# Unsplit float32 operands in the first attention's scores and in the second attention's weighting of its values

## What was changed

In the first attention the turned queries and keys are copied as float32 and not split, so a head's scores are one float32 matmul of 128 columns in place of an fp32r one of 256 columns and one of 128. One head group's scores then fill one bank of PSUM, and units use two banks in turn. VectorE adds the mask in one pass, where it had two adds; it no longer makes the low parts of q and k, and it takes over the scaled copy of k from ScalarE.

In the second attention the turned probabilities and the values are kept in float32. A head's values are weighted by one float32 matmul of 16 columns in place of an fp32r one of 32 columns and one of 16. The copy of the turned probabilities is shared: ScalarE copies the first four heads, VectorE the other four. VectorE normalizes straight from PSUM, without the two instructions that added two partial sums.

```diff
@@ first attention, TensorE
             def score(i, u):
-                pe.wait_ge(s.kT_split, primed(i, UNITS, u + 1))
-                pe.wait_ge(s.qT_split, primed(i, UNITS, u + 1))
-                pe.wait_ge(s.masked, primed(i, UNITS, u))
+                pe.wait_ge(s.kT_copied, primed(i, UNITS, u + 1))
+                pe.wait_ge(s.qT_copied, primed(i, UNITS, u + 1))
                 for h in range(QUAD):
-                    pe.matmul(SCORES[:, h], qT[0][:, h], kT_both[:], start=True, stop=False)
-                    last = pe.matmul(SCORES[:, h, 0], qT[1][:, h], kT[0], start=False, stop=True)
+                    last = pe.matmul(SCORES[:, u % 2, h], qT[:, h], kT[:], start=True, stop=True)
                 last.then_inc(s.scored, 1)
@@ first attention, ScalarE
             def read_turned(i, u):
                 act.wait_ge(s.q_turned, nth(i, UNITS, u + 1))
-                act.activation(qT[0][:], B_QT.rearrange("p (h t) -> p h t", h=QUAD), ACT.Copy).then_inc(s.qT_hi, 1)
-                act.wait_ge(s.k_turned, nth(i, UNITS, u + 1))
-                act.activation(kT[0], B_KT, ACT.Copy, scale=kq_w[:]).then_inc(s.kT_hi, 1)
+                if not (isinstance(u, int) and isinstance(i, int) and u == 0 and i == 0):
+                    act.wait_ge(s.scored, nth(i, UNITS, u))
+                act.activation(qT[:], B_QT.rearrange("p (h t) -> p h t", h=QUAD), ACT.Copy).then_inc(s.qT_copied, 1)
@@ first attention, VectorE
             def read_turned(i, u):
-                dve.wait_ge(s.qT_hi, nth(i, UNITS, u + 1))
-                dve.tensor_tensor(qT[1][:], B_QT.rearrange("p (h t) -> p h t", h=QUAD), f32(qT[0][:]),
-                                  ALU.subtract).then_inc(s.qT_split, 1)
-                dve.wait_ge(s.kT_hi, nth(i, UNITS, u + 1))
-                dve.scalar_tensor_tensor(out=kT[1], in0=B_KT, scalar=kq_w[:], in1=f32(kT[0]),
-                                         op0=ALU.mult, op1=ALU.subtract).then_inc(s.kT_split, 1)
+                dve.wait_ge(s.k_turned, nth(i, UNITS, u + 1))
+                dve.tensor_scalar(kT[:], B_KT, kq_w[:], None, ALU.mult).then_inc(s.kT_copied, 1)
...
-                dve.tensor_tensor(probs[:], SCORES[:, :, 0], mask[:].unsqueeze(1).to_broadcast([P, QUAD, P]),
-                                  ALU.add).then_inc(s.half_masked, 1)
-                dve.wait_ge(s.half_masked, nth(i, UNITS, u + 1))
-                dve.tensor_tensor(probs[:], SCORES[:, :, 1], probs[:], ALU.add).then_inc(s.masked, 1)
+                dve.tensor_tensor(probs[:], SCORES[:, u % 2], mask[:].unsqueeze(1).to_broadcast([P, QUAD, P]),
+                                  ALU.add).then_inc(s.masked, 1)
@@ second attention, TensorE
             def weigh_v(c, b):
                 pe.wait_ge(s.oT_split, primed(c, NB, b))
                 for h in range(HEADS):
                     if h % QUAD == 0:
-                        pe.wait_ge(s.pT_split, primed(c, 2 * NB, 2 * b + h // QUAD + 1))
-
-                    first = (c + b // NB) * (4 * HD) + (h // QUAD) * (2 * HD)
-                    pe.matmul(O[:, 2 * h * HD:2 * (h + 1) * HD], pT[0][:, h], v_flat[:, b % NB, bass.ds(first, 2 * HD)],
-                              start=True, stop=False)
-                    last = pe.matmul(O[:, 2 * h * HD:(2 * h + 1) * HD], pT[1][:, h], v_flat[:, b % NB, bass.ds(first, HD)],
-                                     start=False, stop=True)
+                        pe.wait_ge(pT_copied[h // QUAD], primed(c, NB, b + 1))
+
+                    first = (c + b // NB) * (2 * HD) + (h // QUAD) * HD
+                    last = pe.matmul(O[:, h * HD:(h + 1) * HD], pT[:, h], v[:, b % NB, bass.ds(first, HD)],
+                                     start=True, stop=True)
                 last.then_inc(s.o_made, 1)
@@ second attention, ScalarE
-                for j in range(2):
-                    act.wait_ge(s.p_turned, nth(c, 2 * NB, 2 * b + j + 1))
-                    act.activation(pT[0][:, QUAD * j:QUAD * (j + 1)], PT[:, j].rearrange("p (h q) -> p h q", q=P),
-                                   ACT.Copy).then_inc(s.pT_hi, 1)
+                act.wait_ge(s.p_turned, nth(c, 2 * NB, 2 * b + 1))
+                act.wait_ge(s.o_made, nth(c, NB, b))
+                act.activation(pT[:, 0:QUAD], PT[:, 0].rearrange("p (h q) -> p h q", q=P),
+                               ACT.Copy).then_inc(s.pT_low_copied, 1)
@@ second attention, VectorE
-                for j in range(2):
-                    dve.wait_ge(s.pT_hi, nth(c, 2 * NB, 2 * b + j + 1))
-                    dve.tensor_tensor(pT[1][:, QUAD * j:QUAD * (j + 1)], PT[:, j].rearrange("p (h q) -> p h q", q=P),
-                                      f32(pT[0][:, QUAD * j:QUAD * (j + 1)]), ALU.subtract).then_inc(s.pT_split, 1)
+                dve.wait_ge(s.p_turned, nth(c, 2 * NB, 2 * b + 2))
+                dve.wait_ge(s.o_made, nth(c, NB, b))
+                dve.tensor_copy(pT[:, QUAD:], PT[:, 1].rearrange("p (h q) -> p h q", q=P)).then_inc(s.pT_high_copied, 1)
...
                 dve.wait_ge(s.o_made, nth(c, NB, b + 1))
-                dve.tensor_copy(o_sum[:], o_parts[:, :, 1, :]).then_inc(s.summed, 1)
-                dve.wait_ge(s.summed, nth(c, 2 * NB, 2 * b + 1))
-                dve.tensor_tensor(o_sum[:], o_parts[:, :, 0, :], o_sum[:], ALU.add).then_inc(s.summed, 1)
                 dve.wait_ge(s.inverted, nth(c, NB, b + 1))
-                dve.wait_ge(s.summed, nth(c, 2 * NB, 2 * b + 2))
-                dve.tensor_tensor(o_n[:].rearrange("p (h d) -> p h d", d=HD), o_sum[:],
+                dve.tensor_tensor(o_n[:].rearrange("p (h d) -> p h d", d=HD), O[:, 0:P].rearrange("p (h d) -> p h d", d=HD),
                                   inv_sums[:].unsqueeze(2).to_broadcast([P, HEADS, HD]), ALU.mult).then_inc(s.o_normed, 1)
```

More of the change, by code:

```diff
@@ L333, in attn0_stage @@
         q_n = S.sb("q_n", [P, QUAD, HD])
-        kT_both = S.sb("kT_both", [P, 2, P], F32R)
-        kT = kT_both[:, 0], kT_both[:, 1]
-        qT = S.pair("qT", [P, QUAD, P])
+        kT = S.sb("kT", [P, P])
+        qT = S.sb("qT", [P, QUAD, P])
         v = S.pair("v", [P, 2, HD])
@@ L344, in attn0_stage @@
         B_Y, B_KV, B_Q, B_QT, B_PT, B_O = M.bank[0:6]
-        SCORES = M.psum[:, 6:8, :].rearrange("p b (h s k) -> p (b h) s k", h=2, s=2)
+        SCORES = M.psum[:, 6:8, :].rearrange("p b (h k) -> p b h k", h=QUAD)
         B_KT = B_KV[:, 2 * HD:2 * HD + P]
@@ L349, in attn0_stage @@
         s.k_squared, s.q_squared, s.k_pow, s.q_pow = S.sems("k_squared q_squared k_pow q_pow")
-        s.v_hi, s.kT_hi, s.qT_hi, s.max_ready, s.half_masked = S.sems("v_hi kT_hi qT_hi max_ready half_masked")
+        s.v_hi, s.max_ready = S.sems("v_hi max_ready")
         s.exped, s.inverted, s.p_ready, s.pT_hi, s.oT_hi = S.sems("exped inverted p_ready pT_hi oT_hi")
         s.kv_split, s.q_split, s.o_split, s.v_split = S.sems("kv_split q_split o_split v_split", primed=True)
-        s.k_normed, s.q_normed, s.kT_split, s.qT_split = S.sems("k_normed q_normed kT_split qT_split", primed=True)
+        s.k_normed, s.q_normed, s.kT_copied, s.qT_copied = S.sems("k_normed q_normed kT_copied qT_copied", primed=True)
         s.masked, s.pT_split, s.oT_split, s.y_added = S.sems("masked pT_split oT_split y_added", primed=True)
@@ L387, in project_kv @@
                 pe.wait_ge(s.k_normed, primed(i, UNITS, u))
-                pe.wait_ge(s.kT_split, primed(i, UNITS, u))
+                pe.wait_ge(s.kT_copied, primed(i, UNITS, u))
                 for c in range(KC):
@@ L407, in turn_kq @@
                 pe.wait_ge(s.q_normed, primed(i, UNITS, u + 1))
-                pe.wait_ge(s.qT_split, primed(i, UNITS, u))
+                pe.wait_ge(s.qT_copied, primed(i, UNITS, u))
                 for h in range(QUAD):
@@ L546, in _ @@
                 hi_o(0, 0, h)
-            act.wait_ge(s.kq_ready, 1)
             read_turned(0, 0)
@@ L862, in attn1_stage @@
         w_o = S.pair("w_o", [P, D])
-        v = S.sb("v", [P, NB, P // HD, 2, HD], F32R)
+        v = S.sb("v", [P, NB, P])
         qT = S.pair("qT", [P, TOK])
@@ L871, in attn1_stage @@
         inv_sums = S.sb("inv_sums", [P, HEADS])
-        pT = S.pair("pT", [P, HEADS, P])
-        o_sum = S.sb("o_sum", [P, HEADS, HD])
+        pT = S.sb("pT", [P, HEADS, P])
         o_n = S.sb("o_n", [P, P])
@@ L877, in attn1_stage @@
         s.vT_copied, s.v_turned = S.sems("vT_copied v_turned")
-        s.v_val_hi, s.v_split, s.q_hi, s.k_hi, s.scored = S.sems("v_val_hi v_split q_hi k_hi scored")
-        s.max_ready, s.p_turned, s.pT_hi, s.o_made = S.sems("max_ready p_turned pT_hi o_made")
-        s.inverted, s.summed, s.o_normed, s.o_turned, s.oT_hi = S.sems("inverted summed o_normed o_turned oT_hi")
+        s.v_copied, s.q_hi, s.k_hi, s.scored = S.sems("v_copied q_hi k_hi scored")
+        s.max_ready, s.p_turned, s.o_made = S.sems("max_ready p_turned o_made")
+        s.inverted, s.o_normed, s.o_turned, s.oT_hi = S.sems("inverted o_normed o_turned oT_hi")
```

(15 more changed lines are left out.)

## The program it belongs to

```
# layer 0: 8 tiles of 128 tokens, 32 query heads in 8 groups of 4, head size 128
q = rmsnorm(heads(ln(x) @ Wq.T), q_norm_w);  k = rmsnorm(heads(ctx @ Wk.T), k_norm_w);  v = heads(ctx @ Wv.T)
scores = einsum('bhqd,bhkd->bhqk', q, k) / sqrt(128) + mask
x = x + einsum('bhqk,bhkd->bhqd', softmax(scores), v) @ Wo.T

# layer 1: 32 query heads, 8 key/value heads, head size 16
scores = einsum('bhqd,bhkd->bhqk', q, k) * 16 ** -0.5
x = x + einsum('bhqk,bhkd->bhqd', softmax(scores), v) @ Wo
```

## The kernel as it stood

| | |
|---|---|
| time, median of 3 runs | 2582.6 us (2579.75 to 2584.59) |
| the profiled execution's own time | 2576.43 us |
| its span in the trace | 2574.4 us |
| PE (TensorE matmul) busy | 2222.9 us, 86% |
| PEld (TensorE weight load, overlaps PE) busy | 1854.5 us, 72% |
| DVE (VectorE) busy | 1687.6 us, 66% |
| ACT (ScalarE) busy | 1207.1 us, 47% |
| POOL (GpSimd) busy | 325.6 us, 13% |
| mean granted TensorE clock | 0.928 of full speed |

### One profiled run, no edit

One profiled execution on the slowest core, in us unless ns is written; L12 is line 12 of the kernel. 1 busy time (PEld: TensorE's weight loads), 2 busy tenths in 40 slices (PEclk: granted clock), 3 DMA queues, 4 the chain that ended last, 5 costly groups with the idle time before them and its releaser, 6 DMA issues. The chain is left out here.

```text
span 2574.4 us, 35801 instructions
## 1 busy us (share of the span) xinstructions
PE 2222.9 (86%) x12142; PEld 1854.5 (72%) x12142; DVE 1687.6 (66%) x3392; ACT 1207.1 (47%) x3672; POOL 325.6 (13%) x398
## 2 busy tenths in 40 slices
PE   4999999999699989998799999999999598267842
PEld 4888888888578867776679888888888476156621
DVE  6777777777633455777546646556467688885389
ACT  4665656665422226775144435345354326643343
POOL 1222222222100001000001101011010020010000
PEclk9999999999899998998899999999999799688976
DMA  4100111000011100000110001001000310002000
GB/s 148 42 17 26 42 42 42 17 25 1 25 49 49 49 16 21 13 4 1 43 64 18 33 26 34 18 25 33 17 18 1 107 29 1 0 1 78 23 1 33
DMA packets 25569, 79.40 MB, mean 31 GB/s; under 512 B 3393, under 2 KB 9281, under 8 KB 20033
## 3 DMA queue, kind: packets, MB, share of 16 engines
q1 hardware_dynamic: 25408, 77.31, 8.6%
HBM read 75.20 MB, written 2.10 MB: 30 GB/s over the span
## 5 line engine op out<-in xcount | busy, mean ns | idle before, releaser
L57 PE MATMUL banks<-m_nT_hi,a_w_q_hi 128*128 128x256 f32 x512 | 150.1, 293 | 4.8 <-DVE a_w_q_lo L1747 4.8
L519 ACT ACTIVATE a_probs<-a_probs,a_neg_max 128x128 f32<-128x128 f32 x256 | 99.8, 391 | 103.8 <-DVE a_neg_max L630 103.8
L59 PE MATMUL banks<-m_nT_hi,a_w_q_lo 128*128 128x256 f32 x512 | 144.7, 283 | 0.0
L58 PE MATMUL banks<-m_nT_lo,a_w_q_hi 128*128 128x256 f32 x512 | 144.4, 282 | 0.0
L1640 ACT ACTIVATE a_pT_hi<-banks 128x1024 fp32r<-128x1024 f32 x64 | 65.9, 1029 | 142.5 <-PE banks L1511 142.5
L1732 DVE TENSOR_TENSOR a_pT_lo<-banks,a_pT_hi 128x1024 fp32r<-128x1024 f32 x64 | 78.3, 1223 | 69.0 <-ACT a_pT_hi L1640 69.0
L1612 ACT ACTIVATE a_probs<-banks,a_neg_max 128x256 f32<-128x256 f32 x256 | 117.7, 478 | 9.7 <-DVE a_neg_max L1700 9.6
L57 PE MATMUL banks<-a_w_o_hi,a_oT_hi 128*128 128x512 f32 x288 | 117.1, 407 | 2.3 <-DVE a_oT_lo L647 1.4
L57 PE MATMUL banks<-a_w_q_hi,m_nT_hi 128*128 128x512 f32 x256 | 107.9, 422 | 10.9 <-DVE a_w_q_lo L584 9.5
L58 PE MATMUL banks<-a_w_o_lo,a_oT_hi 128*128 128x512 f32 x288 | 115.7, 402 | 0.0
L59 PE MATMUL banks<-a_w_o_hi,a_oT_lo 128*128 128x512 f32 x288 | 115.4, 401 | 0.0
(11 more groups left out here) (461 smaller groups left out, 7421.0 us busy)
## 6 DMA issues: line engine op xcount, KB each, us to landing
a_raw_q<-in_L_xattn_Wq SPq DMA_DIRECT2D x16, 1024.0 KB, 4.9
a_raw_o<-in_L_xattn_Wo SPq DMA_DIRECT2D x16, 1024.0 KB, 5.0
f_raw_gu<-in_L_ffn_Wgu SPq DMA_DIRECT2D x7, 1024.0 KB, 4.9
a_raw_kv<-in_L_xattn_Wkv SPq DMA_DIRECT2D x12, 512.0 KB, 5.6
f_weights<-in_L_ffn_gate_up SPq DMA_DIRECT2D x22, 256.0 KB, 5.9
f_raw_d<-in_L_ffn_Wd SPq DMA_DIRECT2D x7, 512.0 KB, 3.6
f_weights<-in_L_ffn_down SPq DMA_DIRECT2D x11, 256.0 KB, 3.3
m_x<-in_x SPq DMA_DIRECT2D x1, 2048.0 KB, 8.5
```

Source lines behind the costliest of these rows:

```text
L57: pe.matmul(out, sh, mh, start=first, stop=False)
L58: pe.matmul(out, sh, ml, start=False, stop=False)
L59: return pe.matmul(out, sl, mh, start=False, stop=last)
L519: act.activation(probs[:, h, :], probs[:, h, :], ACT.Exp, bias=neg_max[:, h:h + 1], accum_out=sums[:, h:h + 1]).then_inc(s.exped, 1)
```

## Forecast, written ahead of the run

The prediction took TensorE to bound both touched stages. It summed 24 us for the first attention and 34 us for the second to 58 us, so about 2582.6 us would become 2525 us, range 2506 to 2546.

## Timing with the edit

Faster: a run takes 1.7% less time than it did.

| | before | after |
|---|---|---|
| median of the runs | 2581.8 us (2579.75 to 2584.59) | 2538.35 us (2536.6 to 2541.11) |
| ratio | | 0.9832, 95% interval 0.9815 to 0.9849 |
| span of the profiled execution | 2574.4 us | 2539.3 us |
| PE busy | 2222.9 us | 2204.4 us |
| PEld busy | 1854.5 us | 1853.9 us |

A forecast was written before the change was run, and what follows sets the result against it.

The forecast's parts named there:

- the 24 for the scores: First attention: four float32 score matmuls replace eight, 0.35 to 0.42 us less a unit, 22 to 27 us over 64 units.
- the 34 for the values' stage: Second attention: fewer value matmuls and shorter waits, counted as 1.05 us a step, 34 us over 32 steps, from 30 to 42.
- The bound: Both touched stages: TensorE limits them, busy 613.9 of 637 us in the first attention, 14.1 of 15 in a second-attention stretch.
- The price of a float32 matmul: First attention's scores: four float32 matmuls cost 0.45 to 0.52 us, from the last attention's eight in 1.05 us.
- the 30 us counted for the values: Second attention: half the value matmuls take half the time, 0.93 us less a step, if float32 loads are no dearer.
- VectorE off the path: First attention: VectorE's three instructions less save no time themselves, since it waits there; they only keep it from becoming the limit.
- The second attention's waits: Second attention: output turned without waiting on the normalization, saving 0.20 us and part of the time before it.
- The other side: Both attentions: 16-column float32 matmuls cost as much as their pairs, lower clock some 60 us more, about 2592 us; slower 0.02.

## Looking back

### Why the prediction's time held and its mechanism did not

The forecast was 2525 us, in a range of 2506 to 2546; 2538.35 us was measured. The direction was right and the saving, 43 us, was three quarters of the 58 us forecast. But nearly none of the reasons for it held. That the time fell within the range was luck: of the 58 us, the 24 for the scores and most of the 34 for the values' stage were counted from a price of the new matmuls that does not exist, and most of the 43 us came from places that the forecast put at nothing or at a fraction.

**The bound.** It was said that TensorE bounds both stages. That is right as far as it goes: after the change nearly all of the first attention's units stand at 9.53 to 9.63 us, and a kernel whose only further change was to halve the records of these matmuls (operands rounded to fp32r) took 2503.0 us, 35 us less again. What the busy share of 96% hid is that before the change three units in eight of the first attention, and the steps of the second, were lengthened by waits.

**The price of a float32 matmul.** The forecast took it from the last attention, whose unsplit scores stand in the trace as eight records in 1.05 us, read as eight matmuls. There the program has four matmuls to a tile; each float32 matmul is two records of 0.11 us. So a unit's four float32 score matmuls cost 0.81 us, not 0.45 to 0.52, and replace eight fp32r ones of 0.87 us. The 22 to 27 us counted for the scores and the 30 us counted for the values were not there. The values failed on the condition put to them, that a float32 weight load is no dearer than an fp32r one: with the change a step's eight value matmuls take 1.79 us where the sixteen before took 1.87. With the new matmuls alone, and all of the other engines' work as before, the kernel took 2576.8 us, 1.0006 times the time before (0.9994 to 1.0019); with the matmuls of before and all the rest of the change it took 2537.3 us (0.9857, interval 0.9833 to 0.988). That step could have been caught in the trace of before: the view of the last attention's score line shows 64 records, where the program has 8 tiles of 4.

```profile
L2429 PE MATMUL banks<-a_kT,a_qT x64: 272/275/377, 2412.7 to 2425.0; 128*128 128x128 f32 x64
```

The Trainium skill, in FP8 and Floating Point Precision, section TensorE Precision Notes, says that true float32 takes four passes through the array. This trace agrees for wide matmuls: from a float32 one of 512 columns to the next matmul it is 0.87 us (2417.80 to 2418.67), where fp32r ones of 512 columns follow each other every 0.23 us (422.17 to 422.40); that is 3.8 times as long. It does not for narrow ones: at 128 or 16 columns a float32 matmul takes 0.20 to 0.22 us and an fp32r one 0.10 to 0.12, a factor of two. In the trace both the wide and the narrow float32 matmuls are two records. The timeline of PE before:

```profile
422.17 0.40 PE L59 MATMUL banks<-a_w_o_hi,a_oT_lo 128*128 128x512 f32 x1
422.40 0.40 PE L57 MATMUL banks<-a_w_q_hi,m_nT_hi 128*128 128x512 f32 x1
...
2417.80 1.02 PE L2453 MATMUL banks<-a_features,a_pT 128*128 128x512 f32 x2
2418.67 0.61 PE L2429 MATMUL banks<-a_kT,a_qT 128*128 128x128 f32 x4
```

**VectorE off the path.** The forecast said that VectorE's three instructions less in the first attention lie off the path, since it waits there. This is the step that missed the true cause. VectorE does wait within a unit, but one of the three, the second pass over the scores, stood in the chain from a unit's scores to its turned probabilities: mask, second pass, maximum, exponentials, scaling. TensorE has a fixed stretch of other work to cover that chain, and it did not quite cover it in three units of eight: those where VectorE comes to the mask's add from two weight splits or from the wide one of k and v. They took 10.1 to 10.4 us, and the last group's units 9.9. The change takes 0.73 us out of the chain, and nearly all units take 9.5 to 9.6 us. With that one pass put back the first attention took 672.4 us, against 658.8 with the change and 674.1 before: 13.5 of 15.3 us, by one instruction a unit. The other two, the low parts of q and k, did lie off the path: with these put back, and not the pass over the scores, the stage took 656.6 us.

**The second attention's waits.** Here the forecast counted 0.93 us a step for the matmuls and about 0.4 us for waits, cut to 1.05 us in all for the sake of ScalarE's loop. Measured were 0.0 to 0.1 us for the matmuls and 0.68 us in all for the shortest kind of step, which fell from 6.50 to 5.82 us at full clock; the stage lost 21.9 us over its 32 steps. ScalarE did not come to be the limit: from the first to the last value matmuls it is busy 141.4 of 201.7 us. Two handovers did it. That the output would be turned without its wait was forecast; that the probabilities' handover costs as much was not. The output is normalized straight from PSUM, with two VectorE instructions less between the value matmuls and the output's turning: with these two put back, and the low parts left out, the step takes 6.09 us. And the turned probabilities are copied once, by two engines side by side, where ScalarE copied both halves and VectorE then subtracted: with that put back, and the two instructions left out, it takes 6.37 us. The two overlap, 0.27 and 0.55 us for 0.68 in all. Part of the 21.9 us is the clock's: over the steps the granted clock fell to the lower level 10 times before and 5 times after, for 45 and 35 us in all. A step of the shortest kind with such a fall took 7.48 us before, 0.98 more than without; by that, five falls fewer are worth some 5 us, an estimate. They belong to the handovers too: the clock fell 10 times in the kernel with only the matmuls exchanged, and 5 times in the one with all but the matmuls.

**The other side.** The risk named was that these matmuls cost as much as the pairs that they replace, and that the clock then falls; its first half came true, and yet the time fell, since the gain did not come from them. The clock in the second attention's steps stood at 0.91 of full speed after the change and 0.90 before.

So the main cause of the measured 43 us is VectorE's and ScalarE's shorter chains between TensorE's stretches: 15 us in the first attention, nearly all of it by the pass over the scores, and 22 us in the second by the two handovers and the fewer falls of the clock that came with them, in the stages of the traces. The two profiled executions are 35.1 us apart, which is these two less 2 us that the rest of the program took more.

What stays open is the clock. With ScalarE's two copies of the probabilities and VectorE's subtraction put back, but not the two passes over the output, the second attention took 276.6 us, more than the 271.3 us of the kernel before, which has all of them. The granted clock over its steps was 0.83, against 0.90 before, and it fell 17 times, against 10. The mean clocks of its five runs, 0.921 to 0.923, are lower than the 0.923 to 0.929 of the kernel before, timed beside them. TensorE was busy for 218.4 of 228.1 us there and for 207.8 of 222.4 us before; but matmuls last longer at the lower clock, so the busy share follows the clock and cannot tell what sets it. The Trainium skill, in TensorE: Matmul & The Clock Gate, section Part 1: The HAM clock gate, has the clock fall when TensorE has been idle. The traces agree at the start of the second attention, where TensorE did nothing from 948.7 to 952.1 us in the kernel before and the clock then fell. Within the steps the falls come after far less: after the change TensorE was busy all but 0.24 of the 4.50 us ahead of the fall at 1033.0 us. The view gives, for two stretches of the changed kernel, the busy us of PE, PEld, DVE, ACT and POOL, and then the granted clock:

```profile
1028.50:1033.00 4.50, 4.26 (x26) 3.26 (x24) 3.07 (x6) 4.16 (x13) 0.23 (x1) 1.00 0.00 0
1033.00:1036.20 3.20, 3.20 (x13) 2.89 (x13) 1.68 (x3) 2.56 (x11) 1.04 (x1) 0.51 0.27 72
```

Which part of a step brings a fall was not tried.

### What to carry to other kernels

Count the records of a line against the matmuls of the program before taking a price from it: an instruction can be several records. Where TensorE looks busy at 96%, list the lengths of single units before summing instruction counts; units above the floor name the chain that ends them, and one instruction within that chain can be worth more than several beside it. An instruction of an engine that idles elsewhere is not off the path if TensorE's other work just covers the chain that it stands in.

### What the hardware showed that was not expected

- A float32 matmul of 128 or of 16 columns takes 0.20 to 0.22 us, as two records; an fp32r one 0.10 to 0.12 us. So at these widths an unsplit matmul costs what two fp32r matmuls of a split product cost: exchanging them alone gave a ratio of 1.0006 (0.9994 to 1.0019).
- A float32 matmul of 16 columns (1.79 us for eight, 0.22 each) cost no less than one of 128 (0.81 us for four, 0.20 each).
- The granted clock in one stage differed with the same matmuls: 0.91 and 0.83 in two kernels that differ only in what VectorE and ScalarE do between them. It fell with pauses of TensorE as short as 0.24 us in the rows ahead.
